# Head groups in pairs: a new order of steps for the two wide attentions of a two-layer transformer kernel

### Which function is being tuned?

```python
def _cross_attention(q_in, kv_in, wq, bq, wk, bk, wv, bv, wo, bo, bias_k, bias_v):
    qh = (q_in @ wq + bq).reshape(b, q_len, H, K)          # H = 16, K = 128
    kh = (kv_in @ wk + bk).reshape(b, t, H, K)
    vh = (kv_in @ wv + bv).reshape(b, t, H, K)
    kh = concatenate([kh, bias_k])                         # one extra key and value
    vh = concatenate([vh, bias_v])
    weights = softmax(einsum('bqhk,bthk->bhqt', qh, kh) / sqrt(K))
    ctx = einsum('bhqt,bthk->bqhk', weights, vh).reshape(b, q_len, H * K)
    return ctx @ wo + bo

x = x + _cross_attention(_layer_norm(x, ...), xf, ...)     # first wide attention
x = x + _cross_attention(_layer_norm(x, ...), xf, ...)     # second wide attention
x = x + gelu(_layer_norm(x, ...) @ w_fc1 + b_fc1) @ w_fc2 + b_fc2
```

### What was edited?

Q_SLOTS, the number of query buffers, goes from two to four. WIDE gets a new order in which the steps of two groups stand side by side (S4 S5, N4 N5, O2 O3), and the last K and V fills of the first wide attention are placed elsewhere. The places of the splits, named by step, are not edited.

```diff
-Q_SLOTS = 2
+Q_SLOTS = 4
...
 WIDE = {
-    0: "Q0 Q1 S0 S1 N0 T0 Q2 N1 P0 T1 S2 Q3 N2 P1 O0 T2 S3 N3 Q4 P2 O1 T3 S4 N4 "
-       "Q5 P3 O2 T4 S5 N5 Q6 P4 O3 T5 S6 N6 Q7 P5 O4 T6 S7 N7 P6 O5 T7 O6 P7 O7",
-    1: "Q0 Q1 S0 N0 T0 S1 Q2 N1 P0 T1 S2 N2 Q3 P1 O0 T2 S3 N3 Q4 P2 O1 T3 S4 Q5 "
-       "N4 P3 O2 T4 S5 Q6 N5 P4 O3 T5 S6 N6 Q7 P5 O4 T6 S7 N7 P6 O5 T7 P7 O6 O7",
+    0: "Q0 Q1 S0 S1 Q2 N0 N1 T0 Q3 T1 P0 S2 S3 Q4 P1 N2 N3 O0 O1 T2 Q5 T3 P2 S4 S5 Q6 P3 N4 N5 O2 O3 T4 Q7 T5 "
+       "P4 S6 S7 P5 N6 N7 O4 O5 T6 T7 P6 P7 O6 O7",
+    1: "Q0 Q1 S0 S1 Q2 N0 N1 T0 Q3 T1 P0 S2 S3 Q4 P1 N2 N3 O0 O1 T2 Q5 T3 P2 S4 S5 Q6 P3 N4 N5 O2 T4 Q7 T5 "
+       "P4 S6 S7 O3 P5 N6 N7 O4 T6 T7 P6 O5 P7 O6 O7",
 }
...
-    ("turn", 3): 1, ("Q", 0): 1, ("T", 0): 2, ("N", 7): 1, ("out", 7): 1, ("turn", 4): 2, ("Q", 8): 1, ("T", 8): 2,
+    ("turn", 3): 1, ("Q", 0): 1, ("T", 0): 1, ("PV", 5): 1, ("T", 7): 1, ("PV", 7): 1, ("turn", 4): 2, ("Q", 8): 1, ("T", 8): 2,
     ("PV", 9): 1,
```

### Where does the old version spend its time?

One profiled execution on the slowest core, in us unless ns is written; L12 is line 12 of the kernel. 1 busy time (PEld: TensorE's weight loads), 2 busy tenths in 40 slices (PEclk: granted clock), 3 DMA queues, 4 the chain that ended last, 5 costly groups with the idle time before them and its releaser, 6 DMA issues.

```text
span 222.7 us, 4383 instructions; the slowest of 8 cores (219.0 to 222.7 us)
## 1 busy us (share of the span) xinstructions
PE 201.2 (90%) x1709; PEld 189.2 (85%) x1709; DVE 142.3 (64%) x331; ACT 136.7 (61%) x274; POOL 105.6 (47%) x62
## 2 busy tenths in 40 slices
PE   1786986998998998999999999999999999988994
PEld 1674975997987997998898999997999999887993
DVE  3182976458889677899465565618577656547681
ACT  2338239735476836975669867788536988751830
POOL 4355745951404183499504456438950268126400
PEclk9966799699999999999999999999999999999999
DMA  5993899400493235386810623225371232000001
GB/s 114 182 305 131 149 349 274 176 3 0 88 377 103 80 109 191 118 227 195 271 43 1 191 96 113 78 97 188 116 245 38 79 113 79 0 3 0 1 3 47
DMA packets 8437, 27.70 MB, mean 124 GB/s; under 512 B 928, under 2 KB 2144, under 8 KB 8416
## 3 DMA queue, kind: packets, MB, share of 16 engines
q1 hardware_dynamic: 8368, 27.39, 40.8%
q10 hardware_dynamic: 48, 0.02, 0.0%
HBM read 27.13 MB, written 0.28 MB: 123 GB/s over the span
## 4 chain that ended last, share of the span: by engine, by line
PE 61%; DMA 12%; ACT 9%; DVE 7%; POOL 5%; issue 2%; SPq 2%; DVEq 0%; ACTq 0%
PE fill L254 28%; PE acc L254 14%; PE C L993 7%; DMA heads<-in_cT 5%; DMA stage<-in_w_units 5%; POOL ring_lo L471 4%; PE S L972 4%; ACT ring_hi L516 3%; PE C L922 2%; PE fill L930 2%; ACT scores L557 2%; PE PT L982 1%; PE PT L910 1%; DVE z L661 1%; DMA bv_scratch<-bv_raw 1%
## 5 line engine op out<-in xcount | busy, mean ns | idle before, releaser
L471 POOL TENSOR_TENSOR ring_lo<-stage,ring_hi 128x1024 fp32r<-128x1024 f32 x39 | 94.4, 2435 | 91.4 <-ACT ring_hi L516 91.3
L516 ACT ACTIVATE ring_hi<-stage 128x1024 fp32r<-128x1024 f32 x44 | 45.8, 1062 | 11.2 <-DMA stage<-in_w_units 11.1
L254 PE MATMUL fill<-hT_hi,ring_hi 128*128 128x256 f32 x108 | 32.6, 306 | 3.2 <-POOL ring_lo L471 2.5
L254 PE MATMUL fill<-hT_hi,ring_lo 128*128 128x256 f32 x108 | 30.5, 287 | 0.0
L254 PE MATMUL fill<-hT_lo,ring_hi 128*128 128x256 f32 x108 | 29.1, 292 | 0.0
L777 DVE SCALAR_TENSOR_TENSOR ctxT_lo<-C,small_sb,ctxT_hi 128x256 fp32r<-128x256 f32 x32 | 14.0, 479 | 18.9 <-ACT ctxT_hi L595 18.9
L254 PEld LDWEIGHTS fill<-hT_hi,ring_hi 128*128 128x128 f32 x108 | 21.1, 196 | 5.0 <-POOL ring_lo L471 2.7
L574 ACT ACTIVATE kT_early<-fill,bk_rel 128x256 f32<-128x256 f32 x28 | 11.7, 471 | 18.2 <-PE fill L254 18.2
L254 PEld LDWEIGHTS fill<-hT_hi,ring_lo 128*128 128x128 f32 x108 | 21.2, 196 | 0.0
L254 PE MATMUL fill<-ring_hi,c_hi 128*128 128x256 f32 x68 | 20.8, 306 | 0.0
L254 PEld LDWEIGHTS fill<-hT_lo,ring_hi 128*128 128x128 f32 x108 | 20.2, 195 | 0.3
(11 more groups left out here) (109 smaller groups left out, 493.4 us busy)
## 6 DMA issues: line engine op xcount, KB each, us to landing
stage<-in_w_units SPq DMA_DIRECT2D x44, 512.0 KB, 4.3
bv_rel<-bv_scratch SPq DMA_DIRECT2D x4, 512.0 KB, 6.1
rows_sb<-in_rows SPq DMA_DIRECT2D x1, 896.0 KB, 12.8
x_sb<-in_x SPq DMA_DIRECT2D x1, 256.0 KB, 2.7
heads<-in_cT SPq DMA_DIRECT2D x1, 256.0 KB, 11.9
out<-x_sb SPq DMA_DIRECT2D x2, 128.0 KB, 1.8
small_sb<-in_small SPq DMA_DIRECT2D x1, 188.0 KB, 3.7
masks<-in_masks SPq DMA_DIRECT2D x1, 160.0 KB, 10.7
```

Of the source, the lines that this page charges most:

```text
L254: done = pe.matmul(out, weights(a, part), moving(b, part), start=(first and n == 0), stop=(last and n == len(products) - 1))
L471: pool.tensor_tensor(lo[:, :], raw(key[0])[:, :], hi[:, :].bitcast(F32), ALU.subtract).then_inc(unit_lo[False].sem, 1)
L516: act.activation(unit(u)[0][:, :], raw(u)[:, :], ACT.Copy).then_inc(unit_hi.sem, 1)
```

### What were the times without the change?

| what | value |
|---|---|
| median of 3 runs | 226.01 us (224.54 to 226.05) |
| profiled execution: its time | 224.49 us |
| its span on the slowest core | 222.7 us |
| TensorE matmul busy | 201.2 us, 90% |
| VectorE busy | 142.3 us, 64% |
| ScalarE busy | 136.7 us, 61% |
| GpSimd busy | 105.6 us, 47% |
| first wide attention, Q0 to the end of O7 | 105.5 to 152.3 us |
| second wide attention | 156.4 to 202.4 us |
| TensorE's waits, 105 to 195 us, all together | 1.1 us |

### What was expected?

TensorE was taken to bound both wide layers. A longer ScalarE and VectorE chain added +12, +2.8 and +1.3, layer ends +0.5, cheaper fills -1.3: total +15.3, so 241 us, range 232 to 247.

### What happened to the run time?

Slower: a run takes 11.3% more time than it did.

The changed kernel takes 250.7 us (249.1 to 252.42, 4 runs) against 225.41 us, a ratio of 1.113 (95% interval 1.104 to 1.122): 25.3 us slower. In a second series it took 250.1 us (five runs) against 226.19. The profiled execution took 252.42 us, span 250.6.

A forecast was written before the change was run, and what follows sets the result against it.

The forecast's parts named there:

- Slower, by over 1%: Whole kernel: predicted outcome, given chance 0.86, against 0.07 for within 1% and 0.07 for faster by over 1%.
- TensorE was full before: Both wide layers: TensorE waits only 1.1 us in 90 us; half the fill changes go, saving 1.3 us in all.
- The new chain: Wide layers, T2 to T4 through ScalarE and VectorE: 12.5 us against 9.5; two such rounds per layer, +12; third round 10.5.
- The sum without its splits and ends: Both wide layers: the forecast's +15.3 us without 4.2 us of splits and 0.5 us of layer ends, 10.6 us.
- query copies 0.94; split 1.06: Links of the T2-to-T4 chain in the wide layers: query copies take 0.94 us, the weight split 1.06 us.
- Ends of the layers: +0.5: Ends of the wide layers: a term of the sum, claimed to add 0.5 us in all.
- The strongest other side: ScalarE and VectorE waits overlap more, TensorE stays full, only the saved 1.3 us shows: 224.5 us; no separate chance given.

### Why was the prediction wrong?

The main cause of the measured outcome is the splitting of the weights. Each split kept its place in the list, named by a step, and with the steps reordered seven units were split only 3 to 5 TensorE steps ahead of their first use, where it had been 7 to 8. TensorE then waited for them, 8.6 us for GpSimd's low parts in the two wide attentions, where it had not waited for one before. Moving the splits ahead again, with the pairs kept, took 10.0 us off (244.0 to 234.0 us; the low part of one unit also went from VectorE to GpSimd in it). Moving them back in the old order of steps, with only places of splits changed, cost 10.1 us (225.1 to 235.1 us). Beside this stand the changed order in which units are split, 6.7 us (250.7 to 244.0), and the pairs with all that the change brought along, 9.0 us (234.0 against 225.1). That these three add up to 25.6 us is no proof of its own, as one kernel follows from the other. About 3 us, spread over the terms, is TensorE's lower clock.

- *Slower, by over 1%.* Right in direction (forecast 241 us, 232 to 247; measured 250.7 us, outside the range). A loss of 15.3 us was summed up, and 25.3 came.
- *TensorE was full before, so whatever the reorder saves is at most 1.3 us, and a longer chain shows in full.* This held: in the best kernel with pairs (units in the old order, split early, and the scaling N of a pair ahead of the values step P of its second group) the second wide attention took 42.5 us from its first scores, against 41.5 before. No gain of the pairs shows.
- *The new chain, from one transpose step T to the next but one, alternates between ScalarE and VectorE and lasts 12.5 us with a split, 10.5 without a split and without a second query group, against 9.5 before.* Right in its links, and somewhat too long. With early splits one such round of the second wide attention took 10.6 us (182.76 to 193.32), where the forecast's own terms, 12.5 less the split, give 11.4. The sum without its splits and ends was 10.6 us, and 9.0 us were left with the splits early. Putting N ahead of P, which takes one link out of the chain, gave 3.5 us back.
- *The step that failed: "query copies 0.94; split 1.06".* The split was counted as one ScalarE pass on the way to the next transpose, in two rounds of each attention, 4.2 us in all. The runs gave 10.0 us. The query projection behind a split waits also for the low part, 2.4 us on GpSimd, and that was left out. Nor was it asked of any split when its unit is used now. To look up how many steps lie between a split and the first use of its unit, before and after the diff, would have shown it: 7, 8, 7, 8 for Q4 to Q7 became 4, 3, 4, 3.
- *The second term that failed: "Ends of the layers: +0.5".* It was 6.4 to 6.7 us. Q2 ahead of K11 swapped two units in the order by first use. GpSimd then had four low parts ahead of the norm in place of three (9.50 us against 8.12), and a VectorE pass of 2.3 us fell inside the norm. Undoing the swap made the kernel 6.7 us faster.
- *The clock was not in the sum.* It read 1.00 in both attentions before and 0.97 and 0.90 after. Ninety useless transposes in the waits gave 3.1 us back.
- *The strongest other side, 224.5 us with the waits overlapping,* did not come near; the best kernel with pairs took 230.6 us.

### What carries over to other kernels?

Where preparations are tied to a step by its name, a reorder of the steps moves them too: list for each its distance to the first use before and after, in time of the engine that waits, and price the whole preparation (here 1.06 us on ScalarE and 2.4 on GpSimd), not its first pass. A list sorted by first use can change far from the edit. When the bottleneck engine starts to wait, price the clock as well as the waits.

### What did the runs show of the hardware beyond what was expected?

- A split's low part on VectorE took 1.22 us (median) but 2.33 us where GpSimd was splitting at the same time: in the changed kernel the pass at 109.32 began beside GpSimd's, which ran from 108.20 to 110.56.

```profile
109.32 2.33 DVE L654 TENSOR_TENSOR ring_lo<-stage,ring_hi 128x1024 fp32r<-128x1024 f32 x1
```

  Seen in both kernels; no run isolated it.
- TensorE's clock fell to the lower of its two levels, 1.2 in place of 2.4 GHz, behind waits of only some 2 us. Twelve matmuls of a fill took 2.80 us behind a wait of 2.19 us for `ring_lo` (granted clock 0.76 from 201 to 208 us), against 1.68 behind a wait of 1.13 us, where the clock had stayed up. It had also stayed up behind one wait of 1.98 us, so the length of the last wait alone does not settle it.

```profile
202.79 2.80 PE fill L254 x12
```
